# Moving 41 of 49 edge chunks behind the projection in a graph attention kernel, with an earlier load and a reordered tail block

### What does this kernel compute?

```python
def _L0_gnn_ref(feat, edge_attr, src, dst, W_fc, W_e, attn_h, attn_e, attn_t, bias):
    ft = (feat @ W_fc).reshape(N, H, D)
    eh = jnp.einsum('nhd,hd->nh', ft, attn_h)
    et = jnp.einsum('nhd,hd->nh', ft, attn_t)
    fe = (edge_attr @ W_e).reshape(-1, H, D)
    ee = jnp.einsum('ehd,hd->eh', fe, attn_e)
    e = jax.nn.leaky_relu(eh[src] + ee + et[dst], negative_slope=NEG_SLOPE)
    e_max = jax.ops.segment_max(e, dst, num_segments=N)
    ...
    ex = jnp.exp(e - e_max[dst])
    denom = jax.ops.segment_sum(ex, dst, num_segments=N)
    a = ex / denom[dst]
    msg = ft[src] * a[:, :, None]
    rst = jax.ops.segment_sum(msg, dst, num_segments=N)
    rst = rst + bias[None, :, :]
    return rst.reshape(N, H * D)

def _L1_gnn_ref(features, src, dst, W_src, gamma, beta):
    feat_src = (features @ W_src).reshape(n, HEADS, HEAD_DIM)
    sums = jax.ops.segment_sum(feat_src[src], dst, num_segments=n)
    ...
    x = (x - mean) * jax.lax.rsqrt(var + BN_EPS) * gamma + beta
    return jax.nn.relu(x)

def _L1_ffn_ref(x, router_w, router_b, W1, b1, W2, b2):
    logits = xf @ router_w.T + router_b
    idx = jnp.argmax(logits, axis=-1)
    h = jax.nn.relu(jnp.einsum('nd,ndh->nh', xf, W1[idx]) + b1[idx])
    ...

x = x + _L0_gnn_ref(_layernorm(x, axis=-1), edge_attr_64, src, dst, ...)
x = x + _L0_ffn_ref(_layernorm(x, axis=-1)[None], ...)[0]
x = x + _L1_gnn_ref(_layernorm(x, axis=-1), src, dst, L1_gnn_W_src, L1_gnn_gamma, L1_gnn_beta)
x = x + _L1_ffn_ref(_layernorm(x, axis=-1)[None], ...)[0]
```

### What was edited?

Three edits. First, with `EV = 3` an edge chunk goes with every third projection round only (8 chunks in all); the other 41 follow behind the projection, and the two extra matmuls of each are gone. The loads of the chunks are placed accordingly. Second, the load of the scattered first scores into `F` stands ahead of chunk 36's load instead of ahead of chunk 46's. Third, in the tail block ACT issues its ReLU three rounds ahead instead of two, and PE turns round g+1 before it computes the logits of round g-1 instead of after.

```diff
--- before.py
+++ after.py
@@ -299,6 +299,8 @@
     NQ = ES // QB
     NPT = 7
     HF = ES // NPT
+    EV = 3
+    NE1 = NGR // EV
     with ExitStack() as s:
         X = GX[0:P, 0:NT * D]
         W = sb(s, "Wext", [128, KD, WX])
@@ -443,12 +445,12 @@
                 for q in range(2 + ER, NX):
                     load_x(q)
                 for g in range(NGR):
-                    if g > 0:
-                        load(g - 1 + ER)
+                    if g and g % EV == 0 and g // EV < NE1:
+                        load(g // EV - 1 + ER)
                     store(g)
 
                 sp.dma_start(ETD.rearrange("(p i) h -> p (i h)", i=NT), ETS[0:P, :]).then_inc(etd_out, 16)
-                n = NGR - 1 + ER
+                n = NE1 - 1 + ER
                 load(n)
                 sp.wait_ge(cont_ready, 1)
                 sp.dma_start(CONTD.rearrange("(p j) -> p j", j=ES), CONTB[:, :]).then_inc(cont_out, 16)
@@ -473,12 +475,10 @@
                              allow_slow_non_contiguous=True).then_inc(rq_in, 16)
                 sp.wait_ge(cont_out, 16 + 16 * (QB // UT))
                 sp.dma_start(CONTU[:, 0:NCH * EP], CONTP.unsqueeze(0).to_broadcast([H0, UT, NCH * EP])).then_inc(cu_in, 16)
-                for c in range(n + 3, NCH - 3):
-                    load(c)
-
-                sp.wait_ge(st, 16 * NT)
-                sp.dma_start(F[:, :], STARTD.rearrange("(p j) h -> p (j h)", j=ES)).then_inc(f_in, 16)
-                for c in range(NCH - 3, NCH):
+                for c in range(n + 3, NCH):
+                    if c == NE1 + ER + 24:
+                        sp.wait_ge(st, 16 * NT)
+                        sp.dma_start(F[:, :], STARTD.rearrange("(p j) h -> p (j h)", j=ES)).then_inc(f_in, 16)
                     load(c)
                 pv = PRED.rearrange("(p j) h -> p (j h)", j=ES)
                 for h in range(NPT):
@@ -573,35 +573,36 @@
                 pe.wait_ge(vb_ready, 1)
                 pe.wait_ge(src_ready, 2)
                 for g in range(NGR):
-                    turn_edges(g)
+                    if g % EV == EV - 1:
+                        turn_edges(g // EV)
                     count(2 * g)
                     if g + 1 < NGR:
                         turn(g + 1)
                     if 2 * g + 1 < NCH:
                         count(2 * g + 1)
-                    score(g)
+                    if g % EV == EV - 1:
+                        score(g // EV)
                     project(g)
                 nc.tensor.matmul(pH[0:NT, 0:P], ZB[:, 0:NT], ZB[:, 0:P], start=False, stop=True,
                                  skip_group_check=True).then_inc(counted, 1)
 
-                turn_edges(NGR)
+                turn_edges(NE1)
                 pe.wait_ge(dt_ready, 1)
                 nc.tensor.transpose(pQ[0:P, 0:NT], DT[:, :], ident[0:NT, 0:NT]).then_inc(deg_ready, 1)
-                score(NGR)
-                turn_edges(NGR + 1)
+                score(NE1)
+                turn_edges(NE1 + 1)
 
                 pe.wait_ge(tot, 1)
                 for n in range(2):
                     last = nc.tensor.matmul(pQ[0:P, 64 + n:65 + n], below[0:P, 0:P], TOT[:, n:n + 1], start=True, stop=True)
                 last.then_inc(pre, 1)
-                score(NGR + 1)
+                score(NE1 + 1)
 
                 pe.wait_ge(rtot, 1)
                 nc.tensor.matmul(pT[:, 0:1], below[:, :], TOTR[:, :], start=True, stop=True).then_inc(rpre, 1)
-                late = NGR + 10
-                for c in range(NGR + 2, NCH):
+                late = NE1 + 12
+                for c in range(NE1 + 2, NCH):
                     turn_edges(c)
-                    nc.tensor.matmul(pH[:, 0:D], ident[:, :], W[:, 0, 0:D], start=True, stop=True)
                     if c == late:
                         for b in range(NQ):
                             pe.wait_ge(rq_ready, 1)
@@ -610,7 +611,6 @@
                             nc.tensor.transpose(pF[b % 2][:, 0:QB], RQ[:, b, :], ident[0:QB, 0:QB])
                             nc.tensor.transpose(pF[b % 2][:, 128:128 + QB], GQ[:, b, :], ident[0:QB, 0:QB]).then_inc(rq_T, 1)
                     score(c)
-                    nc.tensor.matmul(pH[:, 0:D], ident[:, :], W[:, 1, 0:D], start=True, stop=True)
 
             @block.scalar
             def _(act):
@@ -655,15 +655,17 @@
                 copy_turned(0)
                 root(1)
                 for g in range(NGR):
-                    copy_edges(g)
+                    if g % EV == EV - 1:
+                        copy_edges(g // EV)
                     if g + 1 < NGR:
                         copy_turned(g + 1)
-                    keep(g)
+                    if g % EV == EV - 1:
+                        keep(g // EV)
                     rows(g)
                     if g + 3 < NGR and chunk_of(g + 3) > chunk_of(g + 2):
                         root(chunk_of(g + 3))
-                copy_edges(NGR)
-                for c in range(NGR, NCH):
+                copy_edges(NE1)
+                for c in range(NE1, NCH):
                     if c + 1 < NCH:
                         copy_edges(c + 1)
                     keep(c)
@@ -2186,12 +2188,12 @@
                     nc.scalar.activation(SD[:, o], MV[:, o, 1], ACT.Sqrt, bias=epsc[0:P, :]).then_inc(sd_ready, 1)
 
                 late = 8
-                relu(0)
-                relu(1)
+                for g in range(3):
+                    relu(g)
                 for g in range(NGR):
                     copy(g)
-                    if g + 2 < NGR:
-                        relu(g + 2)
+                    if g + 3 < NGR:
+                        relu(g + 3)
                     if g and g % CH == 0:
                         roots(g // CH - 1)
                     if g >= late:
@@ -2244,10 +2246,10 @@
 
                 turnz(0)
                 for g in range(NGR + 1):
+                    if g + 1 < NGR:
+                        turnz(g + 1)
                     if g:
                         logits(g - 1)
-                    if g + 1 < NGR:
-                        turnz(g + 1)
                     if g < NGR:
                         turn(g)
 
```

### What does the profiler show before the change?

How to read it: one execution, slowest core, us unless ns; L and a number is a source line. 1 busy time by engine, 2 the same in 40 slices (tenths; PEclk the granted TensorE clock), 3 DMA queues, 4 the chain that set the end, 5 groups by cost and what they waited for, 6 DMA issues and landing times. The chain is left out here.

```text
span 3393.0 us, 49956 instructions
## 1 busy us (share of the span) xinstructions
PE 2546.5 (75%) x12770; PEld 2102.5 (62%) x12770; DVE 1932.6 (57%) x6044; ACT 1278.9 (38%) x4608; POOL 1810.2 (53%) x1887
## 2 busy tenths in 40 slices
PE   5997667667666666578999798888888888747078
PEld 5886566666665565356767576666666666637067
DVE  7971488888888887466554533333333333356345
ACT  2331145555554544323233333333333333354023
POOL 0007777777777775121000377777777777250545
PEclk9996688888888878689888756666666566755589
DMA  6346644444444446620000233333333333320443
GB/s 204 94 119 135 192 110 111 112 111 112 112 112 111 112 111 151 210 73 16 25 25 1 74 106 105 105 106 106 105 106 106 105 105 106 113 59 1 115 139 88
DMA packets 263655, 348.46 MB, mean 103 GB/s; under 512 B 153545, under 2 KB 193599, under 8 KB 262119
## 3 DMA queue, kind: packets, MB, share of 16 engines
q0 software_dynamic: 87936, 235.05, 24.9%
q1 hardware_dynamic: 175446, 110.32, 12.8%
HBM read 288.25 MB, written 61.20 MB: 103 GB/s over the span
## 5 line engine op out<-in xcount | busy, mean ns | idle before, releaser
L1380 POOL DMA_INDIRECT Gb<-normed_rows,SRCT x784 | 743.0, 948 | 594.3 <-SPq L1372 355.6
L1401 PE MATMUL pAb<-HOTb,Gb 128*128 128x128 f32 x3136 | 831.0, 420 | 164.0 <-DMA Gb<-normed_rows,SRCT 135.7
L1401 PEld LDWEIGHTS pAb<-HOTb,Gb 128*128 128x128 f32 x3136 | 649.9, 293 | 345.5 <-DMA Gb<-normed_rows,SRCT 287.0
L1441 DVE TENSOR_TENSOR ACC<-ACC,pAb 128x256 f32 x784 | 330.6, 422 | 644.0 <-PE pAb L1401 571.3
L978 POOL DMA_INDIRECT GX<-ft_rows,SRCT x432 | 414.5, 960 | 131.5 <-issue 130.0
L1060 ACT ACTIVATE ACC<-apA 128x254 f32 x784 | 300.9, 384 | 424.4 <-PE apA L1133 352.1
L1133 PE MATMUL apA<-AHOT,GX 128*128 128x129 f32 x1920 | 306.4, 330 | 84.9 <-DVE GX L1282 84.8
L1133 PEld LDWEIGHTS apA<-AHOT,GX 128*128 128x128 f32 x1920 | 292.2, 242 | 102.9 <-DVE GX L1282 102.5
L1420 ACT ACTIVATE HOTb<-OFFb 128x1024 f32<-128x1024 f32 x98 | 103.6, 1057 | 605.5 <-PE pAb L1401 605.4
L978 POOL DMA_INDIRECT G<-ft_rows,SRCT x288 | 275.6, 957 | 87.6 <-issue 86.3
L1416 ACT ACTIVATE OFFb<-iota,NRELb 128x128 f32<-128x128 f32 x784 | 239.6, 388 | 7.5 <-issue 1.0
(11 more groups left out here) (381 smaller groups left out, 4503.2 us busy)
## 6 DMA issues: line engine op xcount, KB each, us to landing
ebuf<-in_edge_attr_dram SPq DMA_DIRECT2D x49, 448.0 KB
Gb<-normed_rows,SRCT POOLq DMA_INDIRECT x784, 2.8
rows_by_expert<-ffn_PADT SPq DMA_DIRECT2D x1, 10360.0 KB
sT<-rows_by_expert SPq DMA_DIRECT2D x80, 129.5 KB, 2.2
GX<-ft_rows,SRCT POOLq DMA_INDIRECT x480
sums_by_rank<-rrowa SPq DMA_DIRECT2D x49, 128.0 KB, 1.7
sums_by_rank<-rrowb SPq DMA_DIRECT2D x49, 128.0 KB, 1.7
GX<-in_x_dram SPq DMA_DIRECT2D x11, 560.0 KB
```

The costliest lines, as they stand in the source:

```text
L1380: pool.indirect_dma_start(G[g % R][m][:, :], None, TABLE[:, :], bass.IndirectOffsetOnAxis(ap=SRCT[:, t:t + 1], axis=0)).then_inc(g_in[g % ...
L1401: last = nc.tensor.matmul(pA[b][:, o:o + EP], G[k][m][:, c * 128:(c + 1) * 128], HOT[k % 2][:, m, :], start=True, stop=True)
L1441: last = nc.vector.tensor_tensor(acc[:, :, ds(b, EP)], acc[:, :, ds(b, EP)], pA[q][:, o:o + KD * EP].rearrange("p (c r) -> p c r", c=KD), ...
```

### How long did it take before?

| what | value |
|---|---|
| median of 3 runs | 3388.46 us (3386.14 to 3402.56) |
| profiled execution | 3395.07 us, span 3393.0 us, mean granted clock 0.74 |
| busy, whole span | PE 75%, DVE 57%, ACT 38%, POOL 53% |
| projection rounds, 80 to 200 us | DVE busy 115.8 us, PE busy 117.1 us |
| last work of DVE on one-hots, end of counting | 226 us, 238.4 us |
| first scatter, first gather of POOL | 248.2 us, 312.2 us |
| last of the 64 gathers, last score kept | 397.5 us, 396.8 us |
| one wait of PE for an edge load | 17.3 us, to 287.6 us |
| next phase starts | 403.7 us |
| granted clock, 288 to 398 us | 0.66 |
| tail block's loop, first to last turn or logits | 3029 to 3146 us |

### What was expected?

The prediction took PE's 41 chunks behind the projection at 1.2 GHz to set the first phase's end. It summed 3388 + 90 (front) - 12 (tail block) = 3466 us and predicted 3464 us, range 3385 to 3482, slower 0.70.

### What happened to the run time?

Change in run time: +2.3%.

The changed kernel took 3471.86 us (3468.11 to 3479.15, 8 runs) against 3393.7 us for the kernel before (3386.14 to 3402.56, 8 runs): a ratio of 1.0228 with a 95% interval of 1.0212 to 1.0244, slower by 78 us.

What follows compares the result with a forecast made beforehand.

Steps and rivals of the forecast that it cites:

- The loss in the first phase: Behind the projection: 41 chunks of 6.27 us plus some 10 us of load wait, last score near 487 instead of 397 us.
- Where the projection ends: Projection loop: DVE busy 115.8 of 120 us, so taking out 17 chunks moves its end from 238.4 to 220 us.
- The clock: Late chunks behind the projection: expected at 1.2 GHz, 6.27 us each without the second filler matmul, 41 making 257 us.
- The way to a faster kernel that the forecast held against itself: Late chunks stay at 2.4 GHz, 41 x 3.87 = 159 us; tail block gives 12; about 3378 us; chance of faster 0.22.
- Whether the front's loss reaches the end: End of the first phase: GpSimd done near 380 us and idle, next phase starts later, all 90 us reach the end.
- The earlier load of the first scores: First phase: load can come earlier, but its scan is done well before the last chunk; nothing gained.
- The tail block: Tail loop: a turn fills PE's 0.7 us wait in each of 25 rounds, at most 17.0 us, perhaps 12.

### Why the forecast of a slower kernel was right, and which of its terms were off

The forecast was 3464 us (3385 to 3482), slower; measured were 3471.86 us against 3393.7 us before. It came within 8 us partly by luck. The loss in the first phase was put at 90 us and was 99.2 us at the next phase's start; the gain in the tail block was put at 12 us and was 21 us; the two errors of 9 us cancel. Of the rest, 5 us is that the sum started from the 3388 us of three runs, where the median of eight is 3393.7 us; it gives 3466 us, not the 3464 us of its last line.

**The main cause.** 17 of 49 edge chunks were moved from under the projection, where VectorE set much of the pace and leaving them out shortened it by 14.5 us only, to behind it, where TensorE has little else to do and each costs 6.30 us. 41 x 6.30 us = 258 us, and one wait of 15.4 us for an edge load, bring the last score from the counting's end at 223.7 us to 497.4 us by the sum and 497.9 us in the trace. (The sum leaves out two things that cancel: the first two chunks, partly at the higher clock, took 2.9 us less, and the turns of the edges' ranks added 2.9 us.) With one chunk in every projection round again, the first scores' load and the rank turns at their old chunks and everything else as changed, the kernel took 3378.66 us, 93 us less; 17 x 6.30 = 107 us minus the 12.1 us by which its counting ends later would be 95 us. With 37 chunks behind the projection instead of 41, and no other edit, it took 3449.17 us, 23 us less.

**Where the projection ends: right in kind, a little too hopeful.** Forecast was an end at 220 us because VectorE had been busy 115.8 of 120 us there; it was 223.7 us. After the change VectorE was still the busy one. The window of 80 to 120 us before and after (us, busy of TensorE, its weight loads, VectorE, ScalarE, GpSimd, granted clock, DMA share, GB/s), and TensorE's wait for VectorE's one-hots between 50 and 222 us after the change:

```profile
80.00:120.00 40.00, 39.28 (x332) 33.81 (x330) 38.13 (x53) 13.97 (x42) 0.00 (x0) 0.91 0.36 100
...
80.00:120.00 40.00, 33.70 (x276) 26.69 (x274) 38.82 (x55) 10.86 (x37) 0.00 (x0) 0.88 0.23 68
...
PE pH L539 <- DVE F L692: 16.3, 13, 2.5
```

VectorE stays at 38 to 39 of 40 us, TensorE falls from 39.28 to 33.70 us and now waits for VectorE. So freeing TensorE gave 14.5 us and no more.

**The clock: right.** The forecast argued that the clock had fallen even with the two extra matmuls per chunk and that the tail block, without any, ran at 0.50; so the late chunks would run at 1.2 GHz and take 6.27 us. They took 6.30 us at a granted clock of 0.50 from 300 to 480 us. The way to a faster kernel that the forecast held against itself, late chunks at 2.4 GHz and 3.87 us each, did not come about. Its sum was loose as well: 220 + 159 + 10 us put the last score at 389 us, 8 us earlier than before, where the forecast said within 3 us of before.

"TensorE: Matmul & The Clock Gate" of the Trainium skill, section "Part 1: The HAM clock gate (the "warmup" mystery)", says "the default state is throttled, and activity releases the throttle". The runs agree in the direction: the clock was 0.50 with no extra matmul per chunk, 0.64 with two and 1.00 with five. The listed busy time does not tell it, though: it was 153.65 of 180 us at 0.50, and 115.5 of 120 us both at 0.64 and at 1.00.

**The loss of the extra matmuls was not the cause.** Taken away from the kernel before, they cost 5 us (ratio 1.002, 1.0009 to 1.003). Put back into the changed kernel they gave about 10 us. With five for each late chunk the clock was held at 1.00 from 340 to 460 us, and the kernel still took 3442.36 us, 49 us more than before. Two per chunk are a poor bargain: they raise the clock for part of the time and lengthen each chunk at 1.2 GHz (7.26 us instead of 6.30 us).

**Whether the front's loss reaches the end: right, and somewhat larger than said.** Forecast were 90 us; the next phase started 99.2 us later. The last score came at 497.9 us where 487 us were forecast: the wait for an edge load was 15.4 us where 10 us were taken, and the projection ended 3.7 us later than taken. GpSimd finished its 64 gathers at 377.3 us (forecast 380) and waited 125.6 us for the phase to end. All but 5 us of the 99 us are still there when the tail block begins (94.5 us).

**The earlier load of the first scores: nothing gained, as said.** It stands ten chunks earlier in the program but 28 chunks behind the projection stand ahead of it where there were 21, so it was issued at 387.2 us instead of 352.4 us, later and not earlier. The last scatter had begun at 296.3 us. VectorE's scans that need it ran from 400.9 to 414.9 us, and the last two additions behind them then waited 36.3 and 40.7 us for scores, so neither the load nor its place was on the path. It was not tried alone. But each of the 13 chunks that separate the kernel with 37 from the one with 24 behind the projection costs 5.4 us with the load's move among them, no more than the 5.7 us of each of the 4 chunks moved alone.

**The tail block: the mechanism right, the size too small.** The forecast took the 17.0 us of TensorE's listed waits as the most that could come, and 12 us as likely. The loop took 21 us less in the profile (116.1 us from first turn to last logits, then 94.7 us), and this edit alone made the kernel 22 us faster (ratio 0.9938, 0.9916 to 0.9959). TensorE's timeline in the loop (start us, us), first the kernel before, then the changed kernel:

```profile
3093.67 1.89 PE L2241 MATMUL rpL<-RW,rxT 128*125 128x32 f32 x8 [0.68 <-ACT rxT L2172]
3098.07 1.89 PE L2241 MATMUL rpL<-RW,rxT 128*125 128x32 f32 x8 [0.68 <-ACT rxT L2172]
3102.48 1.89 PE L2241 MATMUL rpL<-RW,rxT 128*125 128x32 f32 x8 [0.68 <-ACT rxT L2172]
...
3136.49 1.06 PE L2243 MATMUL rpL<-RW,rxT 128*125 128x32 f32 x8 [0.24 <-ACT rxT L2174]
...
3138.69 1.06 PE L2243 MATMUL rpL<-RW,rxT 128*125 128x32 f32 x8 [0.24 <-ACT rxT L2174]
...
3146.31 1.10 PE L2230 MATMUL mpT<-ident,GX 125*128 125x125 f32 x4 [4.36 <-DVE GX L2301]
...
3154.99 1.89 PE L2243 MATMUL rpL<-RW,rxT 128*125 128x32 f32 x8
...
3158.44 1.89 PE L2243 MATMUL rpL<-RW,rxT 128*125 128x32 f32 x8
```

At 1.2 GHz a round fell from 4.41 us (3102.48 - 3098.07) to 3.45 us (3158.44 - 3154.99), so 0.96 us and not the 0.7 us of the listed wait; over 24 rounds that is 23 us. The weight loads had stood still 1.07 us a round (26.7 us in all before), and that was the better measure. Two further differences about cancel. Ahead of the first stop of TensorE by VectorE, 4.36 us long (its addition comes late behind the router's choice), the clock was mostly at 2.4 GHz (granted 0.85 and 1.00 in the loop's first two stretches of 10 us), where before it was 0.50 over the whole loop; six rounds took 2.20 us each (3138.69 - 3136.49), worth 6 x 1.25 = 7.5 us. The stops by VectorE grew in turn by 9 us, from 4.9 to 14.0 us. Together 23 + 7.5 - 9 is the 21 us measured. Why the clock rose there was not looked into. The windows of the loop, the whole of it before and its first 20 us after the change:

```profile
3029.00:3146.00 117.00, 94.56 (x400) 83.35 (x400) 65.16 (x194) 49.41 (x99) 12.22 (x5) 0.50 0.07 15
...
3124.00:3134.00 10.00, 9.33 (x64) 8.46 (x64) 7.32 (x24) 6.93 (x14) 9.94 (x2) 0.85 0.00 0
3134.00:3144.00 10.00, 6.99 (x57) 6.25 (x56) 8.33 (x27) 6.06 (x13) 1.77 (x4) 1.00 0.01 2
```

### What carries over to other kernels?

Work that is taken out of a loop in which another engine is nearly always busy gains little there (14.5 us for 17 chunks here), and costs its full price where it lands (107 us); price it there, at the clock that the stretch is granted. When filler matmuls are used to hold the clock, look at the granted clock they buy: an amount that only lifts it part of the time can be worth next to nothing (5 to 10 us here), while more of them paid for themselves (29 us less with five per chunk than with none). When a wait in a pipelined loop is to be filled, compare the stall of the weight loads with that of the matmuls: here the larger one was nearer to the gain (1.07 us against 0.7 us a round, for 0.96 us gained).

### What did the runs show of the hardware?

That TensorE is listed as busy does not hold its clock. With PE busy 153.65 of 180 us and no wait of its matmuls in a chunk longer than 0.95 us, the granted clock was 0.50 from 300 to 480 us. In the tail block's loop after the change it was 0.50 even in a stretch that is listed as busy without a gap:

```profile
3174.00:3184.00 10.00, 10.00 (x48) 9.63 (x48) 5.96 (x21) 6.15 (x13) 0.00 (x0) 0.50 0.00 0
```

With two 256-column matmuls added to each late chunk the clock was 0.64 at 115.47 of 120 us busy, and with five it was 1.00 at 115.53 of 120 us busy. The busy times are the same, and what differs is the extra work in each chunk. What in that work raised the clock was not isolated.
